# Mixture-of-experts stage of a recurrent block: experts computed feature-major over 512 tokens, with router weights turned beforehand and the first chunk loaded early

## The diff under test

The experts stage is computed with the features (expert and rank) as rows and 512 tokens as columns, in 8 chunks of 8 feature tiles. The product then has the layout that the contraction with U needs, so it is not transposed. The router weights are transposed once, during the first scores of the full attention, stored to DRAM, and loaded back with each weight repeated on 64 rows (`load_weights`). VectorE multiplies xV by the weights and then the sums by the result; ScalarE takes the high part and GpSimd the low part. The bias product is one pass with its three split products stacked on rows 0, 32 and 64. The loads of xT, cT and half of the weights of chunk 0 are issued in the attention phase. Loops over chunks are unrolled.

```diff
 def phase_weights
-            for k in range(DK):
-                last = nc.tensor.matmul(bank[0:2 * E, 0:D], bT[:, k, :], square["WOT"][:, k, :], ...)
+            for r in range(3):
+                for k in range(DK):
+                    last = nc.tensor.matmul(bank[32 * r:32 * r + 2 * E, 0:D], bT[:, k, :], square["WOT"][:, k, :], ...)
...
+def load_turned(sp, S, xT, cT, done, b, t0):
+    for part in range(2):
+        for k in range(DK):
+            for tile, key in ((xT, "xT"), (cT, "cT")):
+                sp.dma_start(f32(tile[:, part, k, :]), S[key][b, part, k, :, t0:t0 + CH]).then_inc(done, DMA)
+
+def load_weights(sp, S, wb, done, half, b, t0):
+    src = S["w"].rearrange("(f z) b t -> z f b t", z=2)
+    for z in range(2):
+        each = src[z, half * HALF_FT:(half + 1) * HALF_FT, b, t0:t0 + CH]
+        sp.dma_start(wb[z * R:(z + 1) * R],
+                     each.unsqueeze(0).broadcast_to([R, HALF_FT, CH])).then_inc(done, DMA)
...
 def phase_attend_full
+            wait_apart(sp, w_stored, DMA, passed)
+            load_turned(sp, S, X["xT"], X["cT"], X["kt_loaded"], 0, 0)
+            load_weights(sp, S, X["wb"], X["wb_loaded"], 0, 0, 0)
...
+            for w in range(len(w_turns)):
+                act.wait_ge(w_turned, w + 1)
+                nc.scalar.activation(prob[0:2 * E, WAT + w, :], ps_o[0:2 * E, :], ACT.Copy).then_inc(w_copied, 1)
+            act.wait_ge(w_copied, len(w_turns))
+            act.dma_start(S["w"].rearrange("e b t -> e (b t)"), ...).then_inc(w_stored, DMA)
+            act.wait_ge(w_stored, DMA)
             for j in range(NJ):
                 exponential(0, 0, j)
...
                 maximum_scores(0, 0, k, bank_of(0, k))
+                if 0 < k <= len(w_turns):
+                    turn_weights(k - 1)
...
 def phase_combine_experts, sync engine
+            load_weights(sp, S, wb[1], wb_loaded[1], 1, batch(0), tokens(0).start)
+            load_attention(0)
+            load_tokens(1)
+            wait_apart(sp, ws_clear, 1, passed)
+            load_stacked(0)
+            load_normed(0)
+            load_rows(0)
+            load_rows(1)
...
 def phase_combine_experts, tensor engine
+            def front(c, ft):
+                ...
+                if n > 1:
+                    pe.wait_ge(mul1, n - 1)
+                split_matmul(nc, ps_xv[:, o:o + CH], lambda s, k: W["AQ"][:, s, k, ft * P:(ft + 1) * P],
+                             lambda s, k: xT[c % 2][:, s, k, :], DK, True, True).then_inc(xv_ready, 1)
+                if n > 1:
+                    pe.wait_ge(mul2, n - 1)
+                split_matmul(nc, ps_cy[:, o:o + CH], lambda s, k: W["BK"][:, s, k, ft * P:(ft + 1) * P],
+                             lambda s, k: cT[c % 2][:, s, k, :], DK, True, True).then_inc(cy_ready, 1)
...
-                for half in range(2):
-                    for m in range(TT):
-                        c = (half * TT + m) * P
-                        last = nc.tensor.transpose(ps_pt[:, c:c + P], wprod[:, c:c + P], W["ident"][:])
-                    last.then_inc(pt_ready, 1)
...
-                nc.tensor.matmul(ps_out[:, D:2 * D], wT[:], W["bO"][:], start=False, stop=True,
-                                 skip_group_check=True).then_inc(out_ready, 1)
+            def out_experts(c, t):
+                ...
+                nc.tensor.matmul(g_region(t), wT[:, t * P:(t + 1) * P], W["bO"][:], start=True, stop=False,
+                                 skip_group_check=True)
+                for ft in range(FT):
+                    if t == 0:
+                        pe.wait_ge(p_low, FT * c + ft + 1)
+                    for s, m in ((0, 0), (0, 1), (1, 0)):
+                        last = nc.tensor.matmul(g_region(t), pT[:, s, ft, t * P:(t + 1) * P], W["UO"][:, m, ft, :],
+                                                start=False, stop=(ft == FT - 1 and s == 1), skip_group_check=True)
+                last.then_inc(out_ready, 1)
+
+            for c in range(CHUNKS):
+                for ft in range(FT):
+                    front(c, ft)
+                    if 0 <= ft - TURN_AT < TT:
+                        turn(c, ft - TURN_AT)
+                for t in range(TT):
+                    out_attention(c, t)
+                for t in range(TT):
+                    out_experts(c, t)
...
 def phase_combine_experts, other engines
+                nc.vector.tensor_tensor(wx[:, ft % 2, :], ps_xv[:, o:o + CH], wb[ft // HALF_FT][:, ft % HALF_FT, :], ALU.mult
+                                        ).then_inc(mul1, 1)
+                nc.vector.tensor_tensor(wp[:, ft % 2, :], ps_cy[:, o:o + CH], wx[:, ft % 2, :], ALU.mult
+                                        ).then_inc(mul2, 1)
+                nc.scalar.activation(pT[:, 0, ft, :], wp[:, ft % 2, :], ACT.Copy).then_inc(p_high, 1)
+                pool.tensor_tensor(pT[:, 1, ft, :], wp[:, ft % 2, :], f32(pT[:, 0, ft, :]), ALU.subtract
+                                   ).then_inc(p_low, 1)
```

More of the change, by code:

```diff
@@ L226, in _ @@
                 j += 1
-            for k in range(DK):
-                last = nc.tensor.matmul(bank[0:2 * E, 0:D], bT[:, k, :], square["WOT"][:, k, :],
-                                        start=(k == 0), stop=(k == DK - 1))
+            for r in range(3):
+                for k in range(DK):
+                    last = nc.tensor.matmul(bank[32 * r:32 * r + 2 * E, 0:D], bT[:, k, :], square["WOT"][:, k, :],
+                                            start=(k == 0), stop=(k == DK - 1), skip_group_check=True)
             last.then_inc(product, 1)
@@ L817, in phase_attend_full @@
         o_out = n.sb("o_out", [P, TT, G, C])
+        WAT = 4
+        w_turns = [(b, i) for b in range(B) for i in range(NCH)]
         r_top, r_total, r_inv = (prob[:, t, 0:B * KT * 2] for t in range(3))
@@ L829, in phase_attend_full @@
         router_exp = n.sem("router_exp")
+        w_turned = n.sem("w_turned")
+        w_copied = n.sem("w_copied")
+        w_stored = n.sem("w_stored")
         v_loaded = [n.sem(f"v_loaded{q}") for q in range(4)]
@@ L1129, in iteration, with turn_weights @@
                 assert p == NPOS and v == KT - LATE
+            def turn_weights(w):
+                if w == 0:
+                    pe.wait_ge(router_step, 7)
+                else:
+                    pe.wait_ge(w_copied, w)
+                b, i = w_turns[w]
+                for t in range(TT):
+                    last = nc.tensor.transpose(ps_o[0:2 * E, t * P:(t + 1) * P],
+                                               W["logits"][:, b, i * TT + t, :, :].rearrange("p r e -> p (r e)"),
+                                               W["ident"][:])
+                last.then_inc(w_turned, 1)
             pe.wait_ge(o_clear, 1)
@@ L1649, in router_weights_vector, with phase_combine_experts, batch, tokens @@
     nc.vector.tensor_tensor(logits, logits, each(inv), ALU.mult).then_inc(step, 1)
[L1652 to L1680, removed]
+def phase_combine_experts(nc, W, S, X, x_dram, out_dram):
+    CHUNKS = 2 * NCH
+    FT = 2 * KR // P
+    SPLIT_AT = 2
+    TURN_AT = FT - TT - 1
+    def batch(c):
+        return c % 2
+    def tokens(c):
+        return slice((c // 2) * CH, (c // 2 + 1) * CH)
     with ExitStack() as ctx:
@@ L1685, in phase_combine_experts @@
         x_io = n_.sb("x_io", [P, 2, TT, D])
[L1686 to L1696, removed]
+        xn = n_.sb("xn", [P, TT, D])
+        att = n_.sb("att", [P, TT, D])
+        xT = (X["xT"], n_.sb("xT", [P, 2, DK, CH], F32R))
+        cT = (X["cT"], n_.sb("cT", [P, 2, DK, CH], F32R))
+        wb = (X["wb"], n_.sb("wb", [P, HALF_FT, CH]))
+        wx = n_.sb("wx", [P, 2, CH])
+        wp = n_.sb("wp", [P, 2, CH])
+        pT = n_.sb("pT", [P, 2, FT, CH], F32R)
+        aT = n_.sb("aT", [P, TT, 2, D], F32R)
+        wS = n_.sb("wS", [BIAS_ROWS, CH])
+        wT = n_.sb("wT", [BIAS_ROWS, CH], F32R)
         sums = n_.sb("sums", [P, 2, D])
-        eg = n_.sb("eg", [P, D])
+        th = n_.sb("th", [P, D])
         gate = n_.sb("gate", [P, 2, D])
@@ L1701, in phase_combine_experts @@
         ps_cy = n_.ps("ps_cy", 2 * CH)
-        ps_pt = n_.ps("ps_pt", 2 * CH)
-        ps_out = n_.ps("ps_out", CH)
-        ps_m = n_.ps("ps_m", CH)
+        ps_s = n_.ps("ps_s", 2 * CH)
+        ps_g = n_.ps("ps_g", 2 * CH)
         passed = n_.sem("passed")
-        loaded = [n_.sem(f"loaded{u}") for u in range(2)]
-        stored = [n_.sem(f"stored{u}") for u in range(2)]
+        kt_loaded = [X["kt_loaded"], n_.sem("kt_loaded1")]
+        att_loaded = n_.sem("att_loaded")
+        xn_loaded = n_.sem("xn_loaded")
+        x_loaded = [n_.sem(f"x_loaded{b}") for b in range(2)]
+        stored = [n_.sem(f"stored{b}") for b in range(2)]
+        ws_clear = n_.sem("ws_clear")
+        ws_loaded = n_.sem("ws_loaded")
+        w_high = n_.sem("w_high")
+        w_low = n_.sem("w_low")
+        wb_loaded = [X["wb_loaded"], n_.sem("wb_loaded1")]
         xv_ready = n_.sem("xv_ready")
         cy_ready = n_.sem("cy_ready")
```

(251 more changed lines are left out.)

118 lines of the change are left out of this document (45 added, 73 removed).

## The program it belongs to

```python
def _fused_branch(Q_side, K_side, V, W, U, b, ...):        # T = 2048 tokens, B = 2, D = 256, R = 64, KEXP = 8
    xV = einsum('btd,kdr->btkr', Q_side, V)
    cum_yW = cumsum(einsum('btd,kdr->btkr', K_side, W), axis=1)
    prod = xV * cum_yW
    weights = softmax(gelu(Q_side @ router_w1.T + router_b1) @ router_w2.T + router_b2 + expert_bias)
    out = einsum('btkr,kdr->btd', prod * weights[..., None], U) + weights @ b
    return out / arange(1, T + 1)[None, :, None]

s = full_attention(xn) @ w_o.T + b_o + xn
g = silu((fwd_branch + alpha * inv_branch) @ W_O.T)
x = x + s * g
```

## Baseline

| what | value |
|---|---|
| measured | 2596.01 us median of 3 runs (2595.65 to 2611.66) |
| profiled execution | 2596.03 us, span 2594.4 us |
| TensorE (PE) busy | 2275.7 us, 88% |
| VectorE (DVE) busy | 1828.6 us, 70% |
| ScalarE (ACT) busy | 1465.8 us, 56% |
| GpSimd (POOL) busy | 442.8 us, 17% |
| DMA | 213.86 MB, mean 82 GB/s |

### Its profile

The page is one execution under the profiler, slowest core; times in us unless marked ns, Lnnn a source line. Parts: engine busy times, 40 slices in busy tenths (PEclk is TensorE's granted clock), DMA queues, the critical chain, the costliest instruction groups (busy, mean ns, idle before and its releaser), DMA issues. The chain is left out here.

```text
span 2594.4 us, 45262 instructions
## 1 busy us (share of the span) xinstructions
PE 2275.7 (88%) x15192; PEld 1266.4 (49%) x15192; DVE 1828.6 (70%) x3199; ACT 1465.8 (56%) x2211; POOL 442.8 (17%) x647
## 2 busy tenths in 40 slices
PE   4678589999999999999999999859999967799988
PEld 3456233333333333333333333238888856555568
DVE  2554689999999999999999999313333356677936
ACT  2343167777777777777777777722222222255643
POOL 0000000000000000000000000013333310255645
PEclk9799589999999999999999999979999989576989
DMA  3666900220400403204004000042332259956465
GB/s 118 217 245 238 119 11 3 32 33 7 60 3 12 54 5 41 25 5 61 3 12 54 5 12 5 3 118 66 85 109 74 65 181 356 161 123 133 103 176 163
DMA packets 179609, 213.86 MB, mean 82 GB/s; under 512 B 71808, under 2 KB 121856, under 8 KB 176576
## 3 DMA queue, kind: packets, MB, share of 16 engines
q1 hardware_dynamic: 166576, 192.90, 30.2%
q10 hardware_dynamic: 7152, 13.84, 2.7%
q0 software_dynamic: 5728, 5.00, 0.9%
HBM read 121.41 MB, written 88.87 MB: 81 GB/s over the span
## 5 line engine op out<-in xcount | busy, mean ns | idle before, releaser
L931 DVE TENSOR_REDUCE a_maxes<-a_ps_a 128x2 f32<-128x1024 f32 x1024 | 1201.5, 1221 | 110.5 <-PE a_ps_a L1045 106.6
L996 ACT ACTIVATE a_prob<-a_ps_s 128x512 f32<-128x512 f32 (+1 forms) x1376 | 1035.7, 804 | 365.0 <-PE a_ps_s L1071 359.1
L1071 PE MATMUL a_ps_s<-a_Q,a_K 50*128 50x512 f32 x2048 | 593.9, 453 | 91.2 <-ACT a_prob L996 89.7
L1045 PE MATMUL a_ps_a<-a_K,a_Q 48*128 48x512 f32 x2048 | 550.8, 454 | 28.6 <-DMA a_Q<-s_halves 14.0
L1083 PE MATMUL a_ps_o<-a_prob,a_V 128*17 128x512 f32 x4096 | 540.9, 600 | 0.1
L1071 PEld LDWEIGHTS a_ps_s<-a_Q,a_K 50*128 50x128 f32 x2048 | 277.1, 185 | 508.5 <-ACT a_prob L996 457.9
L1045 PEld LDWEIGHTS a_ps_a<-a_K,a_Q 48*128 48x128 f32 x2048 | 245.2, 189 | 232.6 <-issue 104.9
L889 POOL DMA_DIRECT2D a_Q<-a_m_parts x128 | 64.3, 502 | 1282.7 <-DVE a_m_parts L923 1279.1
L1475 ACT ACTIVATE a_prob<-a_ps_s 128x512 f32<-128x512 f32 (+1 forms) x256 | 136.0, 583 | 134.1 <-PE a_ps_s L1566 131.0
L1416 DVE CUSTOM_DVE_ANT_0 a_scratch<-a_ps_a,k_mask 128x256 f32<-128x256 f32 (+1 forms) x512 | 177.4, 412 | 46.1 <-PE a_ps_a L1530 45.9
L1530 PE MATMUL a_ps_a<-a_K,a_Q 48*128 48x256 f32 (+1 forms) x512 | 128.5, 379 | 31.5 <-DMA a_Q<-s_halves 30.5
(11 more groups left out here) (177 smaller groups left out, 2327.6 us busy)
## 6 DMA issues: line engine op xcount, KB each, us to landing
s_halves<-p_parts SPq DMA_DIRECT2D x64, 512.0 KB, 5.0
s_xT<-p_xT SPq DMA_DIRECT2D x64, 256.0 KB, 4.3
c_xT<-s_xT SPq DMA_DIRECT2D x64, 256.0 KB, 4.8
a_K<-s_halves SPq DMA_DIRECT2D x63, 256.0 KB, 6.7
a_Q<-s_halves SPq DMA_DIRECT2D x186, 64.0 KB, 9.9
s_v<-p_v_out SPq DMA_DIRECT2D x16, 544.0 KB, 4.2
s_cT<-p_cT SPq DMA_DIRECT2D x32, 256.0 KB, 3.5
c_cT<-s_cT SPq DMA_DIRECT2D x32, 256.0 KB, 5.1
```

What stands on the lines that cost most here:

```text
L931: nc.vector.tensor_reduce(maxes[:, :, slot, qt, kc], ps_a[:, o:o + 2 * CH].rearrange("p (z k) -> p z k", z=2), AX.X, ALU.max).then_inc(a_d ...
L996: nc.scalar.activation(prob[:, ring:ring + len(t), :].rearrange("p r q -> p (r q)"), ps_s[:, bank:bank + len(t) * CH], ACT.Exp, scale=scal ...
L1045: last = nc.tensor.matmul(ps_a[:, o + side * CH:o + (side + 1) * CH], Q[rows, q0:q0 + P], K[rows, k0:k0 + CH], start=True, stop=True)
L1071: last = nc.tensor.matmul(ps_s[:, bank + x * CH:bank + (x + 1) * CH], K[rows, k0:k0 + P], Q[rows, q0:q0 + CH], start=True, stop=True)
```

## Measured

Change in run time: -2.4%.

The changed kernel takes 2530.2 us (median of 4 runs, 2525.01 to 2544.44) against 2595.83 us before (median of 4): a ratio of 0.9756, 95% interval 0.9717 to 0.9794. The profiled executions took 2525.01 us (span 2523.4) and 2596.03 us (span 2594.4), 71.0 us apart in their spans.

The account below looks back on a forecast made before the run. The prediction took TensorE to bound the experts stage. Savings of 48 us (tiles) and 16 us (start), less 3 us (first chunk) and 1 us (prologue), gave 60 us: 2536 us, between 2518 and 2558.

Parts of the forecast that it names:

- TensorE's stream: Experts stage: TensorE is busy throughout at full granted clock, so what is taken off it comes off the time.
- The size: Experts stage, per tile: transposes go and the bias becomes one pass, saving 1.5 us, or 48 us over 32 tiles.
- The start: Start of the experts stage: with tokens and weights already loaded, TensorE begins some 16 us earlier.
- The first chunk: Experts stage, first chunk: stacked weights issued late behind the attention rows hold ScalarE and VectorE, losing about 3 us.
- The attention prologue: Attention phase, before the experts: turning the router weights adds about 1 us.
- The other side: Experts stage: DMA at only 110 GB/s makes a chunk 55 us, loses about 120 us, time about 2656 us; held unlikely.

## Looking back

### Why the prediction held, and which terms were off

**TensorE's stream was the limit, and it got shorter.** The prediction took the experts stage to be bound by TensorE, so that whatever leaves its stream comes off the time. That is the main cause. A tile of 128 tokens went from 11.10 to 9.48 us, 1.62 us less, which is 52 us over 32 tiles, of the 65.6 us by which the median fell (2595.83 to 2530.2 us, ratio 0.9756 with an interval of 0.9717 to 0.9794). With eight transposes per tile put back on TensorE alone, reading and feeding nothing, a tile took 0.88 us more. With the bias as a full-precision matmul again it took 0.69 us more. The router weights' transpose had 0.11 us in the kernel before (from its start to the next). The three add up to 1.68 us, against 1.62 measured. So the new order of the work (512 tokens at a time, features as rows) pays by what it removes from TensorE; no gain of its own is left to explain. The two put-backs were tried one at a time, and the sum takes it that they add.

**The size: 1.5 us per tile was forecast, 1.62 came.** The sum was read off the tile before, 1.80 us from the bias to the next front less 0.3 us that stay. That missed what lies just outside this stretch: in the kernel before the step from the last of the 24 matmuls to the bias took 0.21 us instead of 0.12, and the 12 matmuls behind the transposes took 2.88 us where the next 12 took 2.80. The bias was priced at the 0.5 us between its own 0.62 us and one pass of 0.12 us. Put back, it cost 0.69 us: on both sides of it a step between starts grew from 0.12 us, to 0.24 behind it and to 0.21 ahead of it. The Trainium skill, FP8 and Floating Point Precision, section TensorE Precision Notes, says that a true FP32 product takes four passes through the array. By that the bias would cost three passes of 0.12 us more, 0.36 us (an estimate from that section); the trace has it as two instructions with 0.62 us to the next start, 0.50 us more than the one pass, and the tile shows 0.69 us more, so the measured price is the one to use.

**The start: 16 us were forecast, 16.9 came, for two reasons instead of one.** The prediction put all of it down to loading early. With the same loads issued after the barrier again, but still waited for by themselves, the first matmul came 10.3 us after the first issue, where the kernel before needed 17.0. So early loading is worth 10.3 us and waiting apart 6.7 us: before, the first matmul waited on one semaphore for all 14 loads, four slow attention loads among them, which took 7.65 us to issue, although the eight token loads that it reads had landed 10.1 us after the first issue. The forecast of the size did not need this split: with the tokens there already the first matmul starts at once, whatever it waited for before. The Trainium skill, DMA: Bandwidth & Descriptors, section Issuing engines are not separate DMA queues, calls the time to initiate a DMA usually small beside the DMA; for these loads the trace does not agree: the four took 7.65 us to issue before, of 11.2 us from the first issue to the last landing, and 10.47 us with the loads issued late. In the changed kernel the same four took 4.32 us; what sets the time was not tried.

**The first chunk: a loss of 3 us was allowed; it runs 6.7 us long, but the kernel before lost 9.0 us the same way.** It takes 44.6 us against 37.9 for the others. The prediction named one cause, the stacked weights that are issued behind the attention rows: ScalarE waited 7.2 us for them and TensorE stood still for 2.2 us. It left out the clock. The granted clock was 0.57 in the first 7 us of the stage, after an idle time of 8 us, and 0.76 in the 7 us around the gap (1.00 is the higher of the two levels, 2.4 GHz). The first 18 matmuls took 6.90 us, where the same 18 take 4.20 us in the second chunk, so 2.7 of the 6.7 us lie there; the gap and the slow matmuls behind it make up the rest. Against the kernel before this is no loss at all: 32 tiles of 11.10 us are 355.2 of the 364.2 us of its stage, so 9.0 us were waits and slow matmuls in its first two tiles and its last, which the prediction did not count (its first matmuls, too, ran at a granted clock of 0.61, from 1715 to 1732 us). The term came out as a gain of some 2 us: the stage shrank by 54.2 us, and the tiles make up 51.8 of them.

**The attention prologue: a loss of 1 us was allowed, and it loses 3 to 4 us.** The prediction gave no working for this term. A turn of the router weights takes TensorE 0.95 us and a unit of scores 0.72 us, and with a turn behind every unit a unit came every 1.70 us instead of every 1.13, the pace of VectorE's maxima before. The turns also wait for ScalarE to copy the one before out of their bank, but that is not the price: with a turn after every second unit this wait was gone, and turn and unit still took 1.67 us. There 2.3 of the 3.8 us came back and 1.5 stayed: a turn and two units take TensorE 2.27 us at best, against 2.26 us for two units at VectorE's pace.

**The other side: DMA did not hold it up.** The fear was that a chunk of 6 MB would move at only 110 GB/s. In the steady stretch the kernel moved 163 GB/s, with TensorE busy for 189.70 of 189.70 us.

In the two traces the terms are 51.8 us from the tiles (48 were forecast), 16.9 from the start (16), some 2 from the first chunk (-3) and -3.2 from the prologue (-1), about 68 us where 60 were forecast; layer 1, which no edit touched, was 3.4 us shorter, so that the spans are 71.0 us apart, and the medians are 65.6 apart. The mechanism held in the tiles. Of the two loss terms one had the wrong sign, and their errors of 5 and 2 us partly cancelled. The range of 2518 to 2558 us holds the 2530.2 us.

### What to carry to other kernels

Where an engine is busy for the whole of a stage, price a change of layout by the spacing of starts on that engine, removed instructions against added ones, and look then at the first chunk and at the prologue. Count what the old kernel loses there as well before calling the new one's a loss: here 6.7 us stood against 9.0. Give each load the semaphore of the consumer that needs it first: here that alone was worth 6.7 us at one barrier. A small job put into a loop that another engine paces is free only up to the slack of each turn of that loop: here TensorE's 0.95 us came on top of a unit of 0.72 us, where the loop ran at 1.13 us, and behind every second unit it nearly fitted.

### What the runs showed of the hardware

A full-precision matmul in a stream of reduced-precision matmuls costs more than its own time, at the two changes of kind and not in the matmuls between. With the bias at full precision the 24 matmuls of 256 columns behind it took 3.05 us instead of 2.81: the first step between starts was 0.24 us and the step from the last one to the next bias 0.21 us, and the steps between stayed at 0.12 us. Behind eight transposes of 128x128 (0.79 us from the first to the next start) the first step was 0.20 us, and the eight cost 0.88 us of a tile, or 0.11 us each. What causes the longer step was not tried.

Stretches of the program that no edit touched differed by up to 15 us of about 500 (layer 1, six traces) and 11 us of about 1421 (attention, the three traces with the same code). An effect of 3 us, as that of the prologue, can be read in the trace of one stretch, not in the time of the kernel.
